# Last feed-forward: four buffers of rests and marks, sixteen largest sought in six groups, places in PSUM, exponentials by pairs

## The diff under test

There are four buffers of marks and of rests instead of two, and five of exponentials instead of three. The first eight of the rest are sought in each of six groups of 170 or 171 columns; the sixteen largest are then taken from these 48 candidates, and the count that checks the cut covers the 48 and the last of each group once more. The weighing of the tile before stands behind the six searches. The places 0 to 15 are copied into PSUM once, and the last threshold step is one instruction with two scalars per row. ACT makes exponentials for two tiles in a row. The aim of the threshold is 121 above it instead of 120.

```diff
+GROUPS = 6
+GROUP_AT = [n * N_PROC // GROUPS for n in range(GROUPS + 1)]
+CAND = 8 * GROUPS
-AIM = K_PROC - 8
+AIM = K_PROC - 7
...
+        places16 = psum[0:TP, 5, 0:16]
...
             for i in range(NT):
                 e.wait_ge(thr_final, i + 1)
-                if i >= 2:
-                    e.wait_ge(counted_c, i - 1)
-                    e.wait_ge(searched, i - 1)
-                e.tensor_scalar(below[:, i % 2, :], ...)
+                n = len(rest)
+                if i >= n:
+                    e.wait_ge(counted_c, i - n + 1)
+                    e.wait_ge(searched, i - n + 1)
+                e.tensor_scalar(below[i % n], acts[:, i, :], thr[:, i:i + 1], None, ALU.is_lt).then_inc(chosen_pool, 1)
...
                 if t == NT:
                     act_exp(e, 0)
+                    act_exp(e, 1)
                     act_bad(e, 0)
...
-                if t <= NT:
+                if t % 2 == 1 and t < NT:
                     act_exp(e, t - 1)
+                    act_exp(e, t)
...
-            e.scalar_tensor_tensor(thr[:, c], left[:, c], step[:, c], thr[:, c], ALU.mult, ALU.add).then_inc(done, 1)
+            e.tensor_scalar(thr[:, c], left[:, c], step[:, c], thr[:, c], ALU.mult, ALU.add).then_inc(done, 1)
...
             if part == 0:
                 e.wait_ge(chosen_pool, BELOW + 2 * i + 1)
-                e.max(cand[:, i, 1:9], r).then_inc(v_own, v.up())
-                e.tensor_copy(cand[:, i, 0:1], thr[:, c]).then_inc(v_own, v.up())
+                for q in range(GROUPS):
+                    e.max(found[:, q * 8:(q + 1) * 8], r[:, GROUP_AT[q]:GROUP_AT[q + 1]]).then_inc(
+                        *((searched, 1) if q == GROUPS - 1 else (v_own, v.up())))
+                e.tensor_copy(best[:, i, 0:1], thr[:, c]).then_inc(v_own, v.up())
+
+                if weigh is not None:
+                    vec_weigh(e, weigh)
+                e.wait_ge(searched, i + 1)
                 e.wait_ge(v_own, v.n)
             elif part == 1:
-                e.match_replace(r, cand[:, i, 1:9], r, REPLACED).then_inc(v_own, v.up())
+                e.max(best[:, i, 1:9], found[:, 0:CAND]).then_inc(v_own, v.up())
+                lasts = found[:, 0:CAND].rearrange("p (q n) -> p q n", n=8)[:, :, 7]
+                e.tensor_copy(found[:, CAND:], lasts).then_inc(v_own, v.up())
                 e.wait_ge(v_own, v.n)
+                e.match_replace(others, best[:, i, 1:9], found[:, 0:CAND], REPLACED).then_inc(v_own, v.up())
+                e.wait_ge(v_own, v.n)
+                e.max(best[:, i, 9:17], others).then_inc(v_own, v.up())
             elif part == 2:
-                e.max(cand[:, i, 9:17], r).then_inc(searched, 1)
-
-                if weigh is not None:
-                    vec_weigh(e, weigh)
...
             else:
-                e.scalar_tensor_tensor(cut_junk, iota16, left[:, c], cand[:, i, 0:16], ALU.is_equal, ALU.mult,
+                e.scalar_tensor_tensor(cut_junk, places16, left[:, c], best[:, i, 0:16], ALU.is_equal, ALU.mult,
                                        accum_out=cut[:, c]).then_inc(v_own, v.up())
                 e.wait_ge(v_own, v.n)
-                e.tensor_scalar(cut_junk, cand[:, i, 1:17], cut[:, c], None, ALU.is_ge, ALU.add,
+                e.tensor_scalar(count_junk, found, cut[:, c], None, ALU.is_ge, ALU.add,
                                 accum_out=cut_cnt[:, c]).then_inc(v_own, v.up())
-                e.tensor_scalar(bad[:, c], cut[:, c], 0.0, None, ALU.is_le).then_inc(v_own, v.up())
                 e.wait_ge(v_own, v.n)
-                e.tensor_tensor(cut_cnt[:, c], cut_cnt[:, c], left[:, c], ALU.not_equal).then_inc(v_own, v.up())
+                e.tensor_scalar(bad[:, c], cut_cnt[:, c], left[:, c], None, ALU.not_equal).then_inc(v_own, v.up())
                 e.wait_ge(v_own, v.n)
-                e.tensor_tensor(bad[:, c], bad[:, c], cut_cnt[:, c], ALU.add).then_inc(bad_ready, 1)
+                e.tensor_scalar(bad[:, c], cut[:, c], 0.0, bad[:, c], ALU.is_le, ALU.add).then_inc(bad_ready, 1)
```

More of the change, by code:

```diff
@@ L358, in build @@
         acts = a_reg[0:TP, 0:NT * N_PROC].rearrange("p (t n) -> p t n", n=N_PROC)
-        wexp = [a_reg[0:TP, 10240:11264], a_reg[0:TP, 11264:12288], htok_flat[:, 4096:5120]]
-        rest = htok_flat[:, 0:2048].rearrange("p (r n) -> p r n", r=2)
+        wexp = [a_reg[0:TP, 10240:11264], a_reg[0:TP, 11264:12288], htok_flat[:, 4096:5120],
+                w_reg[0:TP, 1, 2064:3088], w_reg[0:TP, 1, 3088:4112]]
+        rest = [htok_flat[:, 0:1024], htok_flat[:, 1024:2048], w_reg[0:TP, 1, 0:1024], w_reg[0:TP, 1, 4112:5136]]
         junk = htok_flat[:, 2048:4096].rearrange("p (r n) -> p r n", r=2)
@@ L364, in build @@
         o_act = hT_flat[0:TP, 2000:2512].rearrange("p (r n) -> p r n", r=2)
-        below = hT_flat[0:TP, 3512:4536].bitcast(BF16).rearrange("p (r n) -> p r n", r=2)
+        below = [v.bitcast(BF16) for v in (hT_flat[0:TP, 3512:4024], hT_flat[0:TP, 4024:4536], w_conv_flat[0:TP, 0:512],
+                                           w_conv_flat[0:TP, 512:1024])]
         outT = hT_flat[:, 3012:3512].rearrange("p (r k n) -> p r k n", r=2, k=2)
@@ L370, in build @@
             ch[:, (2 + n) * NT:(3 + n) * NT] for n in range(11))
-        cand = ch[:, 150:150 + 17 * NT].rearrange("p (t n) -> p t n", n=17)
+        best = ch[:, 150:150 + 17 * NT].rearrange("p (t n) -> p t n", n=17)
         iota16 = ch[:, 330:346]
+        places16 = psum[0:TP, 5, 0:16]
         cut_junk = ch[:, 350:366]
+        cand = blk[0:TP, 440:440 + 2 * (CAND + GROUPS)].rearrange("p (r n) -> p r n", r=2)
+        others = blk[0:TP, 560:560 + CAND]
+        count_junk = blk[0:TP, 620:620 + CAND + GROUPS]
         bad_i = blk[0:1, 400:400 + NT].bitcast(I32)
@@ L811, in gpsimd @@
                 e.wait_ge(thr_final, i + 1)
-                if i >= 2:
-                    e.wait_ge(counted_c, i - 1)
-                    e.wait_ge(searched, i - 1)
-                e.tensor_scalar(below[:, i % 2, :], acts[:, i, :], thr[:, i:i + 1], None, ALU.is_lt).then_inc(chosen_pool, 1)
+                n = len(rest)
[3 more added lines that the diff above has]
+                e.tensor_scalar(below[i % n], acts[:, i, :], thr[:, i:i + 1], None, ALU.is_lt).then_inc(chosen_pool, 1)
                 e.wait_ge(chosen_pool, BELOW + 2 * i)
-                e.tensor_tensor(rest[:, i % 2, :], below[:, i % 2, :], acts[:, i, :], ALU.mult).then_inc(chosen_pool, 1)
+                e.tensor_tensor(rest[i % n], below[i % n], acts[:, i, :], ALU.mult).then_inc(chosen_pool, 1)
         def act_z_hi(e, l, i, b):
@@ L887, in act_exp @@
             e.wait_ge(neg_ready, i + 1)
-            if i >= 3:
-                e.wait_ge(w_turned, 2 * (i - 2))
-            e.activation(wexp[i % 3], acts[:, i, :], ACT.Exp, bias=neg_max[:, i:i + 1]).then_inc(exp_ready, 1)
+            if i >= len(wexp):
+                e.wait_ge(w_turned, 2 * (i - len(wexp) + 1))
+            e.activation(wexp[i % len(wexp)], acts[:, i, :], ACT.Exp, bias=neg_max[:, i:i + 1]).then_inc(exp_ready, 1)
         def act_bad(e, i):
@@ L899, in act_count_below @@
                 e.wait_ge(counted_c, i)
-            e.activation(junk[:, 0, :], below[:, i % 2, :], ACT.Identity, accum_out=cnt[:, i:i + 1]).then_inc(counted_c, 1)
+            e.activation(junk[:, 0, :], below[i % len(below)], ACT.Identity, accum_out=cnt[:, i:i + 1]).then_inc(counted_c, 1)
         def act_projected(e, n):
@@ L1385, in vec_refine @@
             e.wait_ge(v_own, v.n)
-            e.scalar_tensor_tensor(thr[:, c], left[:, c], step[:, c], thr[:, c], ALU.mult, ALU.add).then_inc(done, 1)
+            e.tensor_scalar(thr[:, c], left[:, c], step[:, c], thr[:, c], ALU.mult, ALU.add).then_inc(done, 1)
         def vec_choose(e, i, part, weigh=None):
-            c, r = slice(i, i + 1), rest[:, i % 2, :]
+            c, r, found = slice(i, i + 1), rest[i % len(rest)], cand[:, i % 2, :]
             if part == 0:
                 e.wait_ge(chosen_pool, BELOW + 2 * i + 1)
-                e.max(cand[:, i, 1:9], r).then_inc(v_own, v.up())
-                e.tensor_copy(cand[:, i, 0:1], thr[:, c]).then_inc(v_own, v.up())
+                for q in range(GROUPS):
[5 more added lines that the diff above has]
+                e.wait_ge(searched, i + 1)
                 e.wait_ge(v_own, v.n)
             elif part == 1:
-                e.match_replace(r, cand[:, i, 1:9], r, REPLACED).then_inc(v_own, v.up())
+                e.max(best[:, i, 1:9], found[:, 0:CAND]).then_inc(v_own, v.up())
+                lasts = found[:, 0:CAND].rearrange("p (q n) -> p q n", n=8)[:, :, 7]
+                e.tensor_copy(found[:, CAND:], lasts).then_inc(v_own, v.up())
                 e.wait_ge(v_own, v.n)
+                e.match_replace(others, best[:, i, 1:9], found[:, 0:CAND], REPLACED).then_inc(v_own, v.up())
+                e.wait_ge(v_own, v.n)
+                e.max(best[:, i, 9:17], others).then_inc(v_own, v.up())
             elif part == 2:
```

(21 more changed lines are left out.)

## The program it belongs to

```python
process_acts = _gelu(jnp.einsum('bsn,pn->bsp', input_repr, process_input_weights))   # 1250 x 1024
top_p_acts, top_p_idx = jax.lax.top_k(process_acts, 128)
sel_values = process_values[top_p_idx]                                               # 256 wide
p_weights = jax.nn.softmax(top_p_acts, axis=-1)
agg_value = jnp.einsum('bsk,bskd->bsd', p_weights, sel_values)
output_acts = _gelu(jnp.einsum('bsd,od->bso', agg_value, output_input_weights))      # 256 wide, all kept
out = jnp.einsum('bsk,bskm->bsm', top_o_acts, sel_patterns)                          # 512 wide
```

## The kernel as it stood

| what | value |
|---|---|
| median of 3 runs | 1318.26 us (1315.52 to 1320.05) |
| the profiled execution | 1312.12 us, its span 1310.4 us |
| busy in the span | PE 1233.0, DVE 530.4, ACT 442.3, POOL 196.8 us |
| mean granted TensorE clock | 0.984 of full speed |
| 1185 to 1219 us of the span | thresholds of the ten tiles, choice of tiles 0 and 1 |
| 1219 to 1304 us | weighing and products of the ten tiles |

### Its profile

The page is one execution under the profiler, slowest core; times in us unless marked ns, Lnnn a source line. Parts: engine busy times, 40 slices in busy tenths (PEclk is TensorE's granted clock), DMA queues, the critical chain, the costliest instruction groups (busy, mean ns, idle before and its releaser), DMA issues.

```text
span 1310.4 us, 19216 instructions
## 1 busy us (share of the span) xinstructions
PE 1233.0 (94%) x6568; PEld 820.9 (63%) x6569; DVE 530.4 (40%) x1399; ACT 442.3 (34%) x933; POOL 196.8 (15%) x209
## 2 busy tenths in 40 slices
PE   4999899999999899989999999999989999989797
PEld 3555485566456555468877887786565586564465
DVE  8999532111134335100000000001395355667894
ACT  7878532121212110011111111111122442338893
POOL 1000000000000007411111111111363000104480
PEclk9999999999999999999999999999999999989899
DMA  9200000000020110572164312664462000200011
GB/s 226 80 1 1 1 2 1 1 1 1 1 100 30 63 66 1 177 260 72 44 234 160 131 48 63 221 232 165 152 183 88 17 17 2 73 1 1 1 31 50
DMA packets 42977, 98.25 MB, mean 75 GB/s; under 512 B 4142, under 2 KB 6632, under 8 KB 41874
## 3 DMA queue, kind: packets, MB, share of 16 engines
q1 hardware_dynamic: 28642, 68.70, 15.7%
q0 software_dynamic: 6144, 16.45, 4.5%
q10 hardware_dynamic: 8112, 12.08, 2.5%
HBM read 81.02 MB, written 16.17 MB: 74 GB/s over the span
## 4 chain that ended last, share of the span: by engine, by line
PE 72%; DVE 12%; issue 4%; POOL 3%; ACT 3%; DMA 3%; ACTq 1%; DVEq 1%; POOLq 0%; SPq 0%
PE psum L481 36%; PE psum L1944 14%; PE psum L2034 7%; PE psum L1917 3%; POOL slot_tokens L760 3%; PE psum L2196 2%; PE psum L509 2%; PE psum L2062 1%; PE psum L2013 1%; DMA sb_blk<-slot_outs,sb_slot_i 1%; ACT sb_htok L883 1%; DVE sb_x_res L1322 1%; PE psum L2107 1%; DVE sb_stats L489 1%; PE psum L2135 1%
## 5 line engine op out<-in xcount | busy, mean ns | idle before, releaser
L481 PEld LDWEIGHTS psum<-sb_blk,sb_w_reg 128*128 128x128 f32 x1792 | 204.0, 192 | 12.7 <-issue 12.7
L481 PE MATMUL psum<-sb_blk,sb_w_reg 128*128 128x128 f32 x1792 | 205.2, 275 | 1.6 <-issue 1.6
L481 PE MATMUL psum<-sb_w_reg,sb_hT_conv 128*125 128x512 f32 (+1 forms) x376 | 167.2, 594 | 0.0
L1944 PE MATMUL psum<-sb_z_reg_r,sb_hT_conv_r 125*125 125x512 f32 x385 | 163.0, 423 | 0.4 <-DVE sb_z_last L1162 0.4
L1292 DVE TENSOR_TENSOR sb_blk<-sb_blk,psum 128x256 f32<-128x256 f32 x56 | 23.6, 421 | 277.0 <-ACT sb_blk L854 277.0
L481 PEld LDWEIGHTS psum<-sb_w_reg,sb_hT_conv 128*125 128x125 f32 (+1 forms) x376 | 68.4, 188 | 76.4 <-issue 75.8
L1944 PE MATMUL psum<-sb_htok_r,sb_hT_conv_r 125*125 125x512 f32 x285 | 112.9, 396 | 0.0
L481 PE MATMUL psum<-sb_hT_conv,sb_w_reg 128*128 128x416 f32 (+3 forms) x336 | 103.9, 467 | 0.8 <-ACT sb_hT_conv L515 0.8
L2034 PE MATMUL psum<-sb_w_reg,sb_blk 128*128 128x512 f32 x224 | 100.8, 592 | 0.0
L833 ACT CAST sb_hT_conv_r<-sb_a_reg 125x625 fp32r<-125x625 f32 x80 | 56.0, 715 | 116.0 <-PE psum L1944 111.9
L481 PEld LDWEIGHTS psum<-sb_hT_conv,sb_w_reg 128*128 128x128 f32 x336 | 64.8, 197 | 35.0 <-issue 31.2
(11 more groups left out here) (413 smaller groups left out, 1796.6 us busy)
## 6 DMA issues: line engine op xcount, KB each, us to landing
sb_hT_conv<-w_expert SPq DMA_DIRECT2D x7, 2048.0 KB, 9.8
sb_w_reg<-w_expert SPq DMA_DIRECT2D x6, 2048.0 KB, 18.7
sb_hT_conv<-w_expert SPq DMA_DIRECT2D x7, 1024.0 KB, 12.4
slot_outs<-sb_blk ACTq DMA_DIRECT2D x28, 256.0 KB
sb_w_reg<-w_expert SPq DMA_DIRECT2D x6, 1024.0 KB, 20.7
sb_w_reg<-w_gnn SPq DMA_DIRECT2D x1, 4096.0 KB
sb_w_reg<-w_qkv SPq DMA_DIRECT2D x1, 3072.0 KB, 21.6
slot_outs<-sb_blk ACTq DMA_DIRECT2D x1, 2560.0 KB, 10.5
```

The costliest lines, as they stand in the source:

```text
L481: ins = e.matmul(out, l, r, start=(n == 0), stop=(n == len(pairs) - 1))
L1944: ins = e.matmul(psum[0:TP, b, :], counts_at(l, 2 * i + n // NT)[:, s % HALF_T, :], z[s], start=(n == 0), stop=(n == len(pairs) - 1))
```

## Expected

ACT was taken to bound the threshold phase, then DVE and PE nearly level, with PE setting the end; 2.5 us (threshold step) plus 4 us (PE's idle time) made 6.5 us, so 1318.3 becomes 1311.8 us, range 1305.5 to 1316.5.

## Timing with the edit

The kernel needs nearly the same time, 0.4% less.

The changed kernel takes 1311.89 us (median of 18 runs, 1307.43 to 1315.92) against 1315.71 us for the kernel before on the same chips (18 runs, 1313.54 to 1320.05). That is 3.8 us less by the medians (0.997 of it) and 4.9 us by the means; the ratio taken over all the runs is 0.996 with a 95% interval of 0.9949 to 0.997, so 3.9 to 6.7 us less. The three runs known ahead of the prediction had a median of 1318.26 us, 2.6 us above that of the eighteen.

The account below looks back on a forecast made before the run.

Parts of the forecast that it names:

- the forecast of 6.5 us: Whole kernel: 2.5 us from the threshold step plus 4 us from the tile loop, taking 1318.3 to 1311.8 us.
- The threshold step is held up beside GpSimd, and 2.5 us come back: While thresholds are found: ACT waits 2.9 us for DVE's threshold step; with one tensor operand, 2.5 us come back.
- The choice of a tile gets 2 us shorter, and tile 2's failure mark comes that much earlier: Before tile 2's failure sum: DVE's turn is 2 us shorter, so PE's wait for tile 2 shrinks by 2 us.
- the forecast's 1236 us: Start of the last seven turns, to tile 9's sum: 1236 + 7 x 6.8 = 1283.6 against 1287.81, so 4 us.
- From there TensorE sets a pace of 6.8 us a tile: Seven turns to tile 9's sum: DVE falls below PE's 6.8 us a turn, so they run at PE's pace.
- Fewer table loads and more buffers keep ScalarE and GpSimd off the path: In the tile loop: both keep ACT and POOL off the path and add nothing of their own.
- An exact check fails and a branch of 38 us runs: One tile's check: eight or more missing values in one group cost 38 us, giving 1350 us; chance of slower 0.09.

## Afterwards

### Why the time fell by about 4 us, and where the forecast of 6.5 us was wrong

The main cause is two waits for VectorE. ScalarE hardly waits for the threshold step any more (0.7 us instead of 2.9; the thresholds are done 2.4 us sooner), and the mark of tile 2's failures, for which TensorE stands idle, comes 2.1 us sooner behind them. Each is shown by an undo: with the threshold step alone put back the stretch from the first GELU of the activations to the last addition took 124.43 us, with the search alone put back 124.08 us, against 119.93 us in the changed kernel and 124.25 us in the kernel before. Over all runs either undo is level with the kernel before (1.001 and 0.9999 of its time, the changed kernel 0.996). Either takes the whole gain away, 4.5 and 4.1 us, so the two parts are not worth a fixed sum each. In the kernel before, the new threshold step alone was worth 1.2 us in the trace, and nothing that its ten runs could tell.

Point by point:

- *The threshold step is held up beside GpSimd, and 2.5 us come back.* Right in size, and in part in its cause: 38.25 us became 35.87. The step with two tensor operands took 0.22 us alone and up to 2.05 us when GpSimd was multiplying, and it ended with that multiplication; with one tensor operand and two scalars per row it took 0.27 us every time. The Trainium skill, page "SBUF — State Buffer", section "Who interferes with whom", has the rule: VectorE and GpSimd share one pair of ports as a lock, for which a VectorE instruction with two inputs in SBUF contends and one with a single input, outside the 2-port modes, does not. By that rule, the trace agrees for the step, at 0.27 us in twenty of twenty. Beside GpSimd's marking, which takes 2.85 us, the old step was never held for more than about 0.8 us, and was done before the marking ended.

  But of ScalarE's 2.9 us of waits only 1.6 us was the step's own hold-up. The other 1.3 us stood behind the place search, held up for 1.87 us in the same queue; with the new step alone in the kernel before, that wait stayed (1.4 us) and the thresholds took 36.93 us. In the changed kernel the place search takes 0.23 us each time, with one of its two inputs in PSUM. Whether the PSUM input or its new moment freed it there is not shown, as none of the ten started inside a multiplication of GpSimd; beside the marking one with the PSUM input, started 0.6 us into it, took 0.23 us (with the old search put back), where one with both inputs in SBUF, started 0.5 us into it, took 0.68 us (in the kernel before with the new step).

  The forecast also did not see that the step was worth more inside the change. With the old step in it, the thresholds took 40.36 us, 2.1 more than before, with GpSimd working through five tiles without a pause and six steps of 0.6 to 2.0 us.

- *The choice of a tile gets 2 us shorter, and tile 2's failure mark comes that much earlier.* Right: from the end of tile 1's weighing to the mark of tile 2 it was 5.5 us and is 3.7, and the sum came 17.99 us after the last GELU instead of 20.06 (the forecast's 1236 us is 17.96 in this measure). The six searches took 1.5 us, 0.3 more than the one they replace, as estimated.

- *From there TensorE sets a pace of 6.8 us a tile.* This is the step that failed. Seven turns were to take 47.6 us; they took 49.81, as long as before (49.68), and these 2.2 us are what the forecast had too much. TensorE's own pace is even shorter, 6.55 us in the turns in which it never waits. From the failure sum of tile 3 to that of tile 9 its six turns would be 39.3 us and were 42.87. The extra 3.6 us lie in four turns: 1.3 us in the one before tile 5's sum, where VectorE's copy of six elements had been held up for 2.0 us by GpSimd, and 2.3 us in three others, where the GELU came late behind two exponentials and a count. The search did give what was counted: with it alone put back the turns took 51.82 us, 2.0 more. But that is also 2.1 us more than in the kernel before with the same search, so the rest of the change, put at nothing in the forecast, took about 2 us in the loop. Taking back the pairs or the two added rests by themselves did not recover it (49.92 and 50.62 us).

- *Fewer table loads and more buffers keep ScalarE and GpSimd off the path.* Wrong for a single turn, though right on the mean. ScalarE was busy 6.22 of 10 us late in the loop instead of 8.52, yet on each second turn it did a table load, two exponentials, a count and another table load, in sum about 5.8 us instead of 4.8 with one exponential, before the GELU for which TensorE waits (2.5 us in all, 0.6 before). But the pairs are not to blame for the loss as a whole: with the exponentials made singly the waits for the GELU fell to 0.9 us, those for VectorE's mark rose to 4.4 us, the granted clock fell to 0.58 of full speed over 3.5 us behind the longest of them, and the seven turns took 49.92 us. Two limits lay side by side, and taking one away uncovered the other: ahead of that longest wait VectorE's copy had been held up for 2.12 us. With two buffers of rests and marks instead of four the stretch was 0.8 us longer.

- *An exact check fails and a branch of 38 us runs.* It did not happen in the profiled executions: all ten weighings of the changed kernel took the short way.

The median of 1311.89 us lies beside the forecast of 1311.8 us, but by chance: the forecast took 6.5 us from 1318.26, the median of three runs, and the gain was 3.8 us by the medians, from 1315.71 (4.3 us in the traces, 3.9 to 6.7 by the ratio's interval).

What is not shown: how much the loop would win if VectorE's copy and the weighing were never held up. Written as a multiplication by a constant, the copy was held up just as long (503 ns on the mean instead of 504), and a form that escapes was not tried. The nearest price is that of one more hold-up of 2.08 us, which made TensorE wait 1.24 us for the mark of its tile. Nor is shown what the places in PSUM, the aim of 121 and the new place of the weighing are worth by themselves.

### What to carry to other kernels

Before counting on a faster engine, compute the next engine's work turn by turn, not on the mean: a batch of two halves the table loads and lengthens the longest stretch ahead of the product that the next engine wants (5.8 us instead of 4.8 here). Look for tiny VectorE instructions whose mean is several times their shortest length while GpSimd works; the form with a single tensor operand may be free of it, as the threshold step was, and the copy of six elements was not. When an engine waits for an instruction, look at what stands ahead of it in the same queue: 1.3 of the 2.9 us that were put down to the threshold step belonged to the place search. More buffers move GpSimd's work, and with it the hold-ups: among the thresholds the old step was held up six times in the changed kernel, with four buffers, and four times in the kernel before, with two (the kernels differ in more than that), while in the loop it was going back to two that held up a copy for 2.08 us.

### What the runs showed of the hardware

That a VectorE instruction with a single input is held up beside GpSimd too. A copy of 125x6 elements and a multiplication of them by 1.0 took 0.15 us alone and mostly 0.6 to 2.1 us when GpSimd was working, while the same kind on one element per row never took more than 0.16 us in twenty (the line ahead of the threshold step, 147 ns on the mean), and the form on 125x54 elements that also sums took 270 ns on the mean of ten. The two lengths go with what GpSimd does: a copy that starts inside its multiplication ends with it (2.00 us), and one of 0.75 us at 1243.02, inside its marking, ended 1.7 us before the marking did. The Trainium skill, page "SBUF — State Buffer", section "Who interferes with whom", says that a copy and a `tensor_scalar` can enter a 2-port mode that takes the shared pair, the form that writes its accumulator excepted; the first and the last of these rows agree with it.

A change of ScalarE's table cost its load alone, about 1.3 us from the end of one instruction to the start of the next wherever that next one did not wait for data. ScalarE's timeline in the kernel before:

```profile
1238.32 0.15 ACT L894 CAST sb_blk<-psum 1x1 int32<-1x1 f32 x1 [3.36 <-PE psum L2459]
1238.49 1.28 ACT L890 ACT_TABLE_LOAD   x1
1239.79 1.15 ACT L890 ACTIVATE sb_a_reg<-sb_a_reg,sb_blk 125x1024 f32<-125x1024 f32 x1
```

The Trainium skill, page "ScalarE: Activation LUTs", section "What ACT_TABLE_LOAD costs", gives 1283 ns for the load, as here, and 1380 ns more for a drain; between these instructions no such time is to be seen, and the trace decides.
